# A graph attention layer on one core: the one-hot that expands q is built by GpSimd, two double steps ahead of its use

## The chip, the cores and the metric

The kernel runs on one core of a Trainium2 chip. The metric is device time in microseconds (us), the median of several executions. A profile is one further execution, taken by the hardware profiler; its span runs from the first to the last instruction. Engines: PE is TensorE (PEld its weight loads), DVE is VectorE, ACT is ScalarE, POOL is GpSimd, SP is SyncE.

## What is computed

The reference is one graph attention layer over 6250 nodes and 100000 edges, the edges sorted by destination, with feed-forward part and layer norms behind it:

```python
q, k, v = ((h @ W).reshape(n, H, DK) for W in (Wq, Wk, Wv))          # n 6250, H 8, DK 64
e = jnp.einsum('ehd,ehd->eh', k[src], q[dst]) / np.sqrt(DK)
m = jax.ops.segment_max(e, dst, num_segments=n)
ex = jnp.exp(e - m[dst])
z = jax.ops.segment_sum(ex, dst, num_segments=n)
a = jax.ops.segment_sum((ex / z[dst])[:, :, None] * v[src], dst, num_segments=n)
x = _layernorm(h + a.reshape(n, DM) @ Wo, ln1_g, ln1_b)
f = jax.nn.relu(x @ W1 + b1) @ W2 + b2
return _layernorm(h + _layernorm(x + f, ln2_g, ln2_b))
```

## The kernel before

It has three stages. The first computes q, k and v for 49 blocks of 128 nodes, keeps q in SBUF (`q_blk`) and writes k and v as rows of a table `kv_tab` in DRAM. The second walks over the edges, and the third applies `Wo`, the norms and the feed-forward part block by block.

The change lies in the second stage. The edges are cut into 440 steps (`STEPS`) of 256 edges, each step belonging to one block of destination nodes. For each step:

- GpSimd issues two indirect DMAs (`gathers`, L478), each of which brings the k and v rows of 128 edges into a slot of `ring`. They run `LEAD` = 3 steps ahead. They wait until the slot's old v has been summed by TensorE (semaphore `step_summed`).
- A one-hot `oh` (partition = node of the block, column = edge) is built by comparing `locb`, the edges' node numbers broadcast over all partitions, with the partition's own number (`iota_col`). One instruction makes the one-hots of two steps, 128 x 512 elements; two steps together are a double step. `locb` comes by a DMA on SP's queue (L427) into one of two buffers, which waits until the one-hot of two double steps before has been built. `oh` has `OH` = 4 step slots.
- TensorE multiplies `oh` with the block's q (`expand`, L509), so that each edge has its q row in PSUM (`ps_qx`). VectorE multiplies it with k (`product`, L622, in place in `ring`), and VectorE (L628) and ScalarE (L590) sum it by head to scores `est`.
- `LAG` = 8 steps later VectorE (L718) and ScalarE (L573) weight v, TensorE sums it by node (L558, into `ps_a`) with a second one-hot `oht` that VectorE builds (L615), and VectorE adds `ps_a` to the block's running sum (`add`, L695).

Every five steps (a batch) the running maxima of the softmax are worked out, mainly by VectorE: `local_scans` (L637 to L641), `row_scans` (L646 to L657), `maxima` (L663 to L675), `factors` (L680) and `rescale` (L687); GpSimd adds one small one-hot `Am` (`open_node`, L485).

No scheduler is at work: each engine's program is written out by hand in the order in which it runs, and engines wait for one another by semaphores. In VectorE's loop an iteration is: product, on even iterations the one-hot of the step two ahead (L610), what the batch needs, L718, L687 where due, L695, L615, L628. GpSimd's loop holds `open_node` where due and the two gathers of the step three ahead.

Of the kernel before, what the change touches and what calls it, by code (L numbers as in the profile page):

```python
# [12 lines left out]
STEPS = TILES + BLOCKS - 1  # L13
# [12 lines left out]
OH = 4  # L26
# [19 lines left out]
def program(nc, a, out):  # L46
    f32, bf16, i32 = mybir.dt.float32, mybir.dt.bfloat16, mybir.dt.int32
    ALU, ACT, AX = mybir.AluOpType, mybir.ActivationFunctionType, mybir.AxisListType
# [3 lines left out]
    def sb(name, shape, dt=f32):  # L52
        return ctx.enter_context(nc.sbuf_tensor(name, shape, dt))

    def sem(name):
        return ctx.enter_context(nc.semaphore(name))

    def wait(eng, s, n):

        if not isinstance(n, int) or n > 0:  # L60
            eng.wait_ge(s, n)
            if eng is nc.gpsimd and not isinstance(n, int):
                eng.nop(nofuse=True)

    def load8(eng, regs, table, at):

        n = min(8, STEPS - at)
        eng.load(regs[:n], table[0:1, at:at + n])
        return [eng.snap(r, min_val=0, max_val=BLOCKS - 1) for r in regs[:n]]
# [12 lines left out]
    with ctx:  # L82
        R = sb("R", [P, (BLOCKS + 1) * W])
        ring = sb("ring", [P, LANES, UNITS, W])
        oh = sb("oh", [P, OH, 2, P])
        locb = sb("locb", [P, 2, 4 * P], bf16)
# [21 lines left out]
        iota_col = sb("iota_col", [P, 1])  # L108
# [265 lines left out]
        def v_at(s):  # L374
            l, o = (2 * s) % LANES, (2 * s) // LANES % (UNITS - 1)
            return lanes[:, l:l + 2, o * W:(o + 1) * W].rearrange("p a (h d) -> p a h d", h=HEADS)

        def row_at(n):
            l, o = n % LANES, n // LANES % (UNITS - 1)
            return lanes[:, l, o * W:o * W + ROW]  # L380
# [9 lines left out]
        s_loc = [sem(f"loc_in{i}") for i in range(2)]  # L390
        s_mask = [sem(f"batch_masks_in{i}") for i in range(2)]
        s_res = [sem(f"batch_resets_in{i}") for i in range(2)]
        s_oh, s_qx, s_mul, s_redd, s_reda = (sem(n) for n in ("onehot_ready", "q_expanded", "product_ready",
                                                              "vector_heads_summed", "scalar_heads_summed"))
# [13 lines left out]
        def stage(it, after):  # L408

            b = it - after  # L410
            return b // G - 1 if b >= G and b % G == 0 and b // G <= BATCHES else None

        with nc.psum_tensor("ps_qx", [P, 2, 2, D], f32) as ps_qx, \
# [52 lines left out]
            @block.gpsimd  # L466
            def _(pool):
                bound = pool.to_reg(BLOCKS * P - 1)

                def gathers(s):  # L470
                    for n in (2 * s, 2 * s + 1):
                        b = n // J
                        if n % J == 0:
                            wait(pool, s_idx[b % 3], 16 * (b // 3 + 1))
                        wait(pool, s_redd, s - KEEP_K + 1)
                        wait(pool, s_reda, s - KEEP_K + 1)
                        wait(pool, s_pv, s - KEEP_V + 1)
                        pool.indirect_dma_start(out=row_at(n), out_offset=None, in_=kv_tab,  # L478
                                                in_offset=bass.IndirectOffsetOnAxis(ap=idx[:, b % 3, n % J:n % J + 1], axis=0),
                                                bounds_check=bound, oob_is_err=False).then_inc(s_g[n % GS], 16)  # L480

                def open_node(b):
                    wait(pool, s_mask[b % 2], 16 * HEADS * (b // 2 + 1))
                    wait(pool, s_F, b)
                    nc.gpsimd.tensor_scalar(Am[0:ROWS, :], iota_row[0:ROWS, :],  # L485
                                            masks[0:ROWS, b % 2].bitcast(f32)[:, LOC0 // 2:LOC0 // 2 + 1], None,
                                            ALU.is_equal).then_inc(s_am, 1)

                for s in range(LEAD):
                    gathers(s)  # L490
                for it in range(STEPS + LAG):
                    b = stage(it, 1)
                    if b is not None:
                        open_node(b)
                    if it + LEAD < STEPS:
                        gathers(it + LEAD)
# [105 lines left out]
            def _(dve):  # L602
                v = nc.vector
                regs = [dve.alloc_register(f"dve_blk{u}") for u in range(8)]

                def onehot(s):
                    c = s // 2
                    wait(dve, s_loc[c % 2], 16 * (c // 2 + 1))
                    wait(dve, s_qx, s - OH + 2)
                    v.tensor_scalar(oh[:, s % OH:s % OH + 2].rearrange("p s a w -> p (s a w)"), locb[:, c % 2],  # L610
                                    iota_col[:, 0:1], None, ALU.is_equal).then_inc(s_oh, 2)

                def turned_onehot(u):
                    wait(dve, s_pv, u - 1)
                    v.tensor_tensor(oht[:, u % 2], iota_row[:].unsqueeze(1).to_broadcast([P, 2, P]),  # L615
                                    loc_t[:, 2 * u:2 * u + 2].unsqueeze(2).to_broadcast([P, 2, P]), ALU.is_equal).then_inc(s_oht, 1)

                def product(s):
                    wait(dve, s_qx, s + 1)
                    for n in (2 * s, 2 * s + 1):  # L620
                        wait(dve, s_g[n % GS], 16 * (n // GS + 1))
                    v.tensor_tensor(k_at(s), ps_qx[:, s % 2], k_at(s), ALU.mult).then_inc(s_mul, 1)  # L622
# [9 lines left out]
                def local_scans(b):  # L632
                    m = masks[0:ROWS, b % 2]
                    wait(dve, s_eT, b + 1)
                    wait(dve, s_mask[b % 2], 16 * HEADS * (b // 2 + 1))
                    wait(dve, s_w, b)
                    v.tensor_tensor(Xe[0:ROWS, 0:P], ps_m[0:ROWS, 0:P], m[:, INV:INV + P], ALU.add).then_inc(s_X, 1)  # L637
                    wait(dve, s_X, b + 1)
                    v.tensor_tensor_scan(Fm[0:ROWS, 1:P + 1], m[:, SEG:SEG + P], Xe[0:ROWS, 0:P], -BIG, ALU.add, ALU.max).then_inc(s_ends, 1)
                    wait(dve, s_ends, 2 * b + 1)  # L640
                    v.tensor_tensor_scan(Gm[0:ROWS, ::-1], m[:, SEG + P:SEG - 1:-1], Fm[0:ROWS, ::-1], -BIG, ALU.add, ALU.max).then_inc(s_ends, 1)  # L641
# [35 lines left out]
                def factors(b):  # L677
                    wait(dve, s_fe, b + 1)
                    wait(dve, s_F, b)
                    v.scalar_tensor_tensor(selF[0:ROWS, :], sel[0:ROWS, :], df[0:ROWS, 1:2], sel[0:ROWS, :],  # L680
                                           ALU.mult, ALU.subtract).then_inc(s_sel, 1)
# [8 lines left out]
                def add(u, blk):  # L690
# [3 lines left out]
                    wait(dve, s_resc, u // G + 1)  # L694
                    v.scalar_tensor_tensor(to, to, keep_t[:, u:u + 1], ps_a[:, :, 0:W // 2], ALU.mult, ALU.add).then_inc(s_acc, 1)  # L695

                onehot(0)
                for it in range(STEPS + LAG + 1):
                    s, u, r = it, it - LAG, it - LAG - 1
                    if s < STEPS:  # L700
                        product(s)
                    if s % 2 == 0 and s + 2 < STEPS:
                        onehot(s + 2)
                    b = stage(it, 0)
                    if b is not None:
                        local_scans(b)
                    b = stage(it, 1)
                    if b is not None:
                        maxima(b)
                    b = stage(it, 2)  # L710
                    if b is not None:
                        factors(b)
                    if 0 <= u < STEPS:
                        j = 2 * u % J
                        wait(dve, s_wts, u // G + 1)
                        vd = v_at(u)[:, :, 0:W_DVE, :]
                        wd = wts[:, u // G % 2, :].rearrange("p (h j) -> p j h", h=HEADS)[:, j:j + 2, 0:W_DVE]
                        v.tensor_tensor(vd, vd, wd.unsqueeze(3).to_broadcast([P, 2, W_DVE, DZ]), ALU.mult).then_inc(s_wd, 1)  # L718
                    if 0 <= r < STEPS:
                        if r % 8 == 0:  # L720
                            blk = load8(dve, regs, blk_steps, r)
                        if r % G == 0:
                            rescale(r // G, blk[r % 8])
                        add(r, blk[r % 8])
                    if 0 <= u + 1 < STEPS:
                        turned_onehot(u + 1)
                    if s < STEPS:
                        sums(s)
                    b = stage(it, 0)
                    if b is not None:  # L730
                        row_scans(b)
# [309 lines left out]
```

## Time and profile before

| | |
|---|---|
| median of 3 runs | 2923.97 us (2923.93 to 2927.92) |
| the profiled execution | 2927.14 us, of which the span is 2925.4 us |
| busy over the span | PE 90%, DVE 79%, ACT 70%, POOL 43% |
| first stage | to about 520 us |
| second stage (steps) | about 520 to 2475 us |
| third stage | about 2475 to the end |

A row of the list of instructions in order of time (the timeline) gives start, duration, engine, line, operation, output and inputs, and in brackets idle time of the engine before it and what ended it. Starts on one engine are closer together than the durations, since instructions overlap a little; what an instruction costs its engine is read from start to start.

### The profile page before, as it was taken

How to read it: one execution, taken by the hardware profiler on the slowest of the kernel's cores; microseconds unless marked ns; L12 is line 12 of the kernel's file. 1: busy time of each engine (PE TensorE's matmuls, PEld its weight loads, DVE VectorE, ACT ScalarE, POOL GpSimd, SP SyncE). 2: the span in 40 equal slices, each digit the busy share in tenths (PEclk: the TensorE clock that was granted, in tenths of full speed). 3: DMA queues.
4: the chain of work that ended last, by engine and by line, in shares of the span. 5: the costliest groups of instructions: out<-in, count | busy, mean ns of one | idle time of the engine just before them, and what ended most of it. 6: DMA issues, size and time to landing. Idle time of an engine off the chain costs nothing. (4 is left out here: it accounts for less than half of the span.)

```text
span 2925.4 us, 46063 instructions
## 1 busy us (share of the span) xinstructions
PE 2634.8 (90%) x9132; PEld 1512.2 (52%) x9132; DVE 2323.8 (79%) x4683; ACT 2034.7 (70%) x11420; POOL 1259.7 (43%) x1193
## 2 busy tenths in 40 slices
PE   9999999788888888888888888888888887999997
PEld 4444444355555555555555555555555555555554
DVE  3000000699999999999999999999999997799997
ACT  1111111688998998998998998998998997444443
POOL 1000000555555555555555555555555552466555
PEclk9999999999999999999999999999999999999999
DMA  4242221777777777777777777778777774233332
GB/s 143 83 94 77 79 76 69 254 234 231 232 233 232 231 245 231 234 233 230 233 237 238 232 235 230 231 237 241 232 235 228 233 236 155 76 93 94 93 97 75
DMA packets 230592, 541.22 MB, mean 185 GB/s; under 512 B 58851, under 2 KB 94820, under 8 KB 230350
## 3 DMA queue, kind: packets, MB, share of 16 engines
q0 software_dynamic: 127040, 415.93, 44.8%
q1 hardware_dynamic: 102158, 120.64, 14.9%
q10 hardware_dynamic: 1152, 2.10, 0.2%
q8 instruction: 69, 1.13, 0.2%
q14 instruction: 173, 1.42, 0.2%
HBM read 548.67 MB, written 40.54 MB: 201 GB/s over the span
## 5 line engine op out<-in xcount | busy, mean ns | idle before, releaser
L478 POOL DMA_INDIRECT ring<-kv_tab,idx x880 | 942.6, 1071 | 1387.7 <-PE ps_a L558 757.3
L558 PE MATMUL ps_a<-ring,oht 128*128 128x260 f32 x3520 | 869.7, 390 | 233.1 <-DVE R L695 230.7
L590 ACT ACTIVATE ring<-ring 128x64 f32<-128x64 f32 x3520 | 843.9, 243 | 144.6 <-DVE ring L622 144.4
L558 PEld LDWEIGHTS ps_a<-ring,oht 128*128 128x128 f32 x3520 | 645.2, 190 | 563.4 <-issue 484.9
L573 ACT ACTIVATE ring<-ring,wts 128x65 f32<-128x65 f32 x3520 | 885.6, 337 | 0.0
L509 PE MATMUL ps_qx<-R,oh 128*128 x1760 | 851.8, 607 | 14.1 <-DVE oh L610 9.5
L590 ACT ACTIVATION_READ_ACCUMULATOR ring<-ring 128x1 f32 x3520 | 666.7, 189 | 0.0
L622 DVE TENSOR_TENSOR ring<-ps_qx,ring 128x1024 f32<-128x1024 f32 x440 | 530.5, 1206 | 9.0 <-PE ps_qx L509 5.0
L509 PEld LDWEIGHTS ps_qx<-R,oh 128*128 128x128 f32 x1760 | 308.2, 191 | 253.8 <-issue 233.4
L610 DVE TENSOR_SCALAR oh<-locb,iota_col 128x512 f32<-128x512 bf16 x220 | 103.9, 472 | 327.6 <-DMA locb<-loc_d 326.7
L695 DVE SCALAR_TENSOR_TENSOR R<-R,keep_t,ps_a 128x520 f32 x440 | 329.0, 748 | 24.8 <-PE ps_a L558 11.3
L718 DVE TENSOR_TENSOR ring<-ring,wts 128x520 f32<-128x520 f32 x440 | 300.6, 683 | 0.0
L628 DVE TENSOR_REDUCE est<-ring 128x8 f32<-128x512 f32 x440 | 297.8, 677 | 0.1
L233 PE MATMUL ps_v<-ring 128*128 128x512 f32 x392 | 179.0, 599 | 6.0 <-DMA ring<-in_wv 5.9
L814 PE MATMUL ps_o<-ring 128*128 128x512 f32 x392 | 182.3, 609 | 1.6 <-ACT ring L891 1.6
L615 DVE TENSOR_TENSOR oht<-iota_row,loc_t 128x256 f32<-128x256 bf16 x440 | 182.3, 414 | 0.0
L233 PE MATMUL ps_q<-ring 128*128 128x512 f32 x392 | 176.2, 592 | 0.0
L233 PE MATMUL ps_k<-ring 128*128 128x512 f32 x392 | 176.2, 592 | 0.0
L855 ACT ACTIVATE Fm<-Fm,eps 128x1 f32<-128x1 f32 x147 | 43.3, 295 | 146.4 <-DVE Fm L934 146.0
L256 ACT ACTIVATE ring<-ps_v 128x512 f32<-128x512 f32 x49 | 29.3, 597 | 143.7 <-PE ps_v L233 143.6
L233 PEld LDWEIGHTS ps_v<-ring 128*128 128x128 f32 x392 | 74.7, 192 | 99.3 <-issue 95.7
L261 ACT ACTIVATE R<-ps_q 128x512 f32<-128x512 f32 x49 | 29.3, 597 | 139.0 <-PE ps_q L233 139.0
(136 smaller groups left out, 2371.4 us busy)
## 6 DMA issues: line engine op xcount, KB each, us to landing
locb<-loc_d SPq DMA_DIRECT2D x220, 128.0 KB, 4.1
kv_tab<-ring SPq DMA_DIRECT2D x49, 516.0 KB, 2.7
ring<-in_x SPq DMA_DIRECT2D x98, 256.0 KB, 2.7
ring<-kv_tab,idx POOLq DMA_INDIRECT x880, 5.4
ring<-in_xt SPq DMA_DIRECT2D x49, 256.0 KB, 2.6
out<-ring SPq DMA_DIRECT2D x48, 256.0 KB, 3.0
masks<-row_d SPq DMA_DIRECT2D x704, 10.1 KB
resrow<-res_d SPq DMA_DIRECT2D x176, 0.3 KB
```

The lines of the kernel that those rows point to most:

```text
L233: last = nc.tensor.matmul(ps[:, t % 2, :], xt[:, t % 3, c, :], w[:, c, :], start=(c == 0), stop=(c == KC - 1))
L478: pool.indirect_dma_start(out=row_at(n), out_offset=None, in_=kv_tab, in_offset=bass.IndirectOffsetOnAxis(ap=idx[:, b % 3, n % J:n % J + 1 ...
L509: ins = nc.tensor.matmul(ps_qx[:, s % 2, n, :], oh[:, s % OH, n, :], q_blk[:, ds(blk[s % 8], 1), 0:D].rearrange("p a w -> p (a w)"), start ...
L558: ins = nc.tensor.matmul(ps_a[:, n, 0:W // 2], oht[:, u % 2, i, :], vv[:, i, 4 * n:4 * n + 4, :].rearrange("p h d -> p (h d)"), start=(i = ...
L573: ins = nc.scalar.activation(vv[:, i, h, :], vv[:, i, h, :], ACT.Copy, scale=wts[:, u // G % 2, h * J + j + i:h * J + j + i + 1])
L590: ins = nc.scalar.activation(prod, prod, ACT.Copy, accum_out=est[:, s // G % 2, h, j + i:j + i + 1])
L615: v.tensor_tensor(oht[:, u % 2], iota_row[:].unsqueeze(1).to_broadcast([P, 2, P]), loc_t[:, 2 * u:2 * u + 2].unsqueeze(2).to_broadcast([P, ...
L622: v.tensor_tensor(k_at(s), ps_qx[:, s % 2], k_at(s), ALU.mult).then_inc(s_mul, 1)
L628: v.tensor_reduce(est[:, s // G % 2].rearrange("p h j -> p j h")[:, j:j + 2, 0:SUM_DVE], k_at(s)[:, :, 0:SUM_DVE * DK].rearrange("p a (h d ...
L695: v.scalar_tensor_tensor(to, to, keep_t[:, u:u + 1], ps_a[:, :, 0:W // 2], ALU.mult, ALU.add).then_inc(s_acc, 1)
L718: v.tensor_tensor(vd, vd, wd.unsqueeze(3).to_broadcast([P, 2, W_DVE, DZ]), ALU.mult).then_inc(s_wd, 1)
L814: ins = nc.tensor.matmul(ps_o[:], aT[p][:, c * P:(c + 1) * P], wo[c], start=(c == 0), stop=(c == KC - 1))
```

## The change

The function `onehot` moves from VectorE's program to GpSimd's, with the same shape, data and waits (`loc_in` for `locb`, `q_expanded` for the slot of `oh`). GpSimd calls it once before the first gathers and then in each even iteration, ahead of `open_node` and of the gathers. VectorE's program loses its 220 calls.

```diff
@@ GpSimd's program
+                def onehot(s):
+                    c = s // 2
+                    wait(pool, s_loc[c % 2], 16 * (c // 2 + 1))
+                    wait(pool, s_qx, s - OH + 2)
+                    nc.gpsimd.tensor_scalar(oh[:, s % OH:s % OH + 2].rearrange("p s a w -> p (s a w)"), locb[:, c % 2],
+                                            iota_col[:, 0:1], None, ALU.is_equal).then_inc(s_oh, 2)
+
...
+                onehot(0)
                 for s in range(LEAD):
                     gathers(s)
                 for it in range(STEPS + LAG):
+                    if it % 2 == 0 and it + 2 < STEPS:
+                        onehot(it + 2)
                     b = stage(it, 1)
                     if b is not None:
                         open_node(b)
@@ VectorE's program (the function itself goes too)
-                onehot(0)
                 for it in range(STEPS + LAG + 1):
                     s, u, r = it, it - LAG, it - LAG - 1
                     if s < STEPS:
                         product(s)
-                    if s % 2 == 0 and s + 2 < STEPS:
-                        onehot(s + 2)
```

GpSimd in the middle of the second stage, one batch, before; in brackets are the semaphores that a row waits for:

```order
L485 TENSOR_SCALAR Am<-iota_row,masks 80x128 [waits rescale_factors_done,batch_masks_in0]
L478 DMA ring<-kv_tab,idx 128x1032 [waits step_summed,scalar_heads_summed,vector_heads_summed] x2
L478 DMA ring<-kv_tab,idx 128x1032 [waits scalar_heads_summed,step_summed,vector_heads_summed,index_columns_in2]
L478 DMA ring<-kv_tab,idx 128x1032 [waits step_summed,scalar_heads_summed,vector_heads_summed] x7
L485 TENSOR_SCALAR Am<-iota_row,masks 80x128 [waits rescale_factors_done,batch_masks_in1]
```

The same engine after the change:

```order
L486 TENSOR_SCALAR oh<-locb,iota_col 128x512 [waits q_expanded,loc_in1]
L492 TENSOR_SCALAR Am<-iota_row,masks 80x128 [waits rescale_factors_done,batch_masks_in0]
L478 DMA ring<-kv_tab,idx 128x1032 [waits step_summed,scalar_heads_summed,vector_heads_summed] x2
L478 DMA ring<-kv_tab,idx 128x1032 [waits scalar_heads_summed,step_summed,vector_heads_summed,index_columns_in2]
L478 DMA ring<-kv_tab,idx 128x1032 [waits step_summed,scalar_heads_summed,vector_heads_summed]
L486 TENSOR_SCALAR oh<-locb,iota_col 128x512 [waits q_expanded,loc_in0]
```

A one-hot now stands after every fourth gather, and in every other batch directly ahead of `Am` (now L492).

VectorE in two iterations of the second stage, the second an even one, before:

```order
L718 TENSOR_TENSOR ring<-ring,wts 128x2x260
L695 ISA
L695 SCALAR_TENSOR_TENSOR R<-R,keep_t,ps_a 128x520
L615 TENSOR_TENSOR oht<-iota_row,loc_t 128x256
L628 TENSOR_REDUCE est<-ring 128x2x4
L622 TENSOR_TENSOR ring<-ps_qx,ring 128x2x512
L610 TENSOR_SCALAR oh<-locb,iota_col 128x512
L718 TENSOR_TENSOR ring<-ring,wts 128x2x260
L687 ISA
```

And after (the lines of this engine stand 3 further down in the new file):

```order
L718 TENSOR_TENSOR ring<-ring,wts 128x2x260
L698 ISA
L698 SCALAR_TENSOR_TENSOR R<-R,keep_t,ps_a 128x520
L618 TENSOR_TENSOR oht<-iota_row,loc_t 128x256
L631 TENSOR_REDUCE est<-ring 128x2x4
L625 TENSOR_TENSOR ring<-ps_qx,ring 128x2x512
L718 TENSOR_TENSOR ring<-ring,wts 128x2x260
L690 ISA
```

The one-hot between the product and the weighting is gone; nothing else on VectorE has another place.

## Rows read from the trace of the kernel before

**Rows 1.** Busy time by stretch, 1500 to 2000 us: stretch, length, engines' busy us, clock, DMA.

```profile
1500.00:2000.00 500.00, 440.93 (x1597) 270.98 (x1597) 489.57 (x944) 449.81 (x2797) 257.68 (x252) 1.00 0.77 236
```

**Rows 2.** Groups by line, 700 to 2400 us: busy us, mean ns, idle before and its releasers.

```profile
L478 POOL DMA_INDIRECT ring<-kv_tab,idx x773 | 829.6, 1073 | 817.6 <-PE ps_a L558 681.3 <-issue 128.7 <-DVE est L628 4.0
...
L558 PE MATMUL ps_a<-ring,oht 128*128 128x260 f32 x3096 | 762.2, 389 | 200.4 <-DVE R L695 198.7
...
L610 DVE TENSOR_SCALAR oh<-locb,iota_col 128x512 f32<-128x512 bf16 x193 | 91.1, 472 | 0.0
```

**Rows 3.** Timeline, DVE: the additions that begin and end one stretch of ten steps.

```profile
1499.44 0.75 DVE L695 SCALAR_TENSOR_TENSOR R<-R,keep_t,ps_a 128x520 f32 x1
...
1543.45 0.74 DVE L695 SCALAR_TENSOR_TENSOR R<-R,keep_t,ps_a 128x520 f32 x1
```

**Rows 4.** Timeline, DVE and POOL, place C: the one-hot and its neighbours.

```profile
1524.21 0.48 DVE L610 TENSOR_SCALAR oh<-locb,iota_col 128x512 f32<-128x512 bf16 x1
1524.60 0.69 DVE L718 TENSOR_TENSOR ring<-ring,wts 128x520 f32<-128x520 f32 x1
...
1522.98 1.00 POOL L478 DMA_INDIRECT ring<-kv_tab,idx  x1 [0.30 <-issue]
```

**Rows 5.** Timeline, DVE: a batch's first scan step where no one-hot stands ahead.

```profile
1510.37 0.29 DVE L637 TENSOR_TENSOR Xe<-ps_m,masks 80x128 f32<-80x128 f32 x1 [0.22 <-PE ps_m L522]
```

**Rows 6.** Timeline, third stage: a POOL instruction and the DVE one beside it.

```profile
2600.28 1.46 DVE L999 TENSOR_SCALAR ring<-ring,Fm 128x512 f32<-128x512 f32 x1
...
2600.18 1.27 POOL L907 TENSOR_TENSOR ring<-ring 128x512 f32<-128x512 f32 x1 [2.94 <-DVE ring L992]
```

**Rows 7.** One line's instructions (L999, L973, L953 in turn): ns min/median/max.

```profile
L999 DVE TENSOR_SCALAR ring<-ring,Fm x49: 539/1454/1461, 2525.7 to 2917.8; 128x512 f32<-128x512 f32 x49
...
L973 DVE TENSOR_TENSOR ring<-R,Xe x49: 682/927/932, 2489.2 to 2889.7; 128x512 f32<-128x512 f32 x49
...
L953 DVE TENSOR_TENSOR ring<-ps_f,ring x49: 691/692/693, 2511.2 to 2908.4; 128x512 f32<-128x512 f32 x49
```

**Rows 8.** Timeline, second stage: a weighting and a gather that starts just behind it.

```profile
1517.40 0.69 DVE L718 TENSOR_TENSOR ring<-ring,wts 128x520 f32<-128x520 f32 x1
...
1517.46 1.50 POOL L478 DMA_INDIRECT ring<-kv_tab,idx  x1 [0.30 <-issue]
```

**Rows 9.** One line's instructions, L485 (POOL): ns min/median/max, shape.

```profile
L485 POOL TENSOR_SCALAR Am<-iota_row,masks x88: 609/622/635, 548.3 to 2447.7; 80x128 f32<-80x128 bf16 x88
```

**Rows 10.** Groups of POOL by shape, whole span: busy us, mean ns.

```profile
L907 POOL TENSOR_TENSOR ring<-ring 128x512 f32<-128x512 f32 x49 | 62.5, 1276 | 143.3 <-DVE ring L992 143.3
...
L294 POOL MEMSET ring<- 128x3072 f32 x1 | 2.7, 2663 | 24.0 <-DVE ring L358 24.0
```

**Rows 11.** Timeline, place B: DVE's row scans; POOL's gather and `Am`.

```profile
1514.15 0.31 DVE L655 TENSOR_TENSOR_SCAN carry<-resrow,datarow 1x80 f32<-1x80 f32 x1
1514.39 0.29 DVE L657 TENSOR_TENSOR_SCAN carry<-resrow,datarow 1x80 f32<-1x80 f32 x1
...
1512.30 0.99 POOL L478 DMA_INDIRECT ring<-kv_tab,idx  x1 [0.30 <-issue]
1513.33 0.62 POOL L485 TENSOR_SCALAR Am<-iota_row,masks 80x128 f32<-80x128 bf16 x1
```

**Rows 12.** Timeline, place A: DVE's one-hot and weighting; POOL's gather.

```profile
1505.50 0.47 DVE L610 TENSOR_SCALAR oh<-locb,iota_col 128x512 f32<-128x512 bf16 x1
1505.89 0.69 DVE L718 TENSOR_TENSOR ring<-ring,wts 128x520 f32<-128x520 f32 x1
...
1504.40 0.99 POOL L478 DMA_INDIRECT ring<-kv_tab,idx  x1 [0.30 <-issue]
```

**Rows 13.** Timeline, start of the second stage, DVE and POOL.

```profile
525.35 0.49 DVE L610 TENSOR_SCALAR oh<-locb,iota_col 128x512 f32<-128x512 bf16 x1 [326.67 <-DMA locb<-loc_d]
529.80 1.23 DVE L622 TENSOR_TENSOR ring<-ps_qx,ring 128x1024 f32<-128x1024 f32 x1 [3.97 <-PE ps_qx L509]
...
520.46 0.99 POOL L478 DMA_INDIRECT ring<-kv_tab,idx  x1 [466.55 <-DMA idx<-src_d]
```

More of the change, by code:

```diff
@@ L604, in _ @@
                 regs = [dve.alloc_register(f"dve_blk{u}") for u in range(8)]
[L606 to L611, printed above, removed]
                 def turned_onehot(u):
```

## The prediction

> **What bounds the kernel now.** Only the second stage changes, so I read its busy times first. From 1500 to 2000 us VectorE is busy 489.6 of 500 us, TensorE 440.9, ScalarE 449.8, GpSimd 257.7 [rows 1]. The groups by line say who waits for whom: TensorE's sums L558 wait 198.7 us for VectorE's additions, GpSimd's gathers are idle 817.6 us, nearly all of it until TensorE has summed, and the one-hot L610 has no idle time ahead of it [rows 2]. VectorE is the bound, by a margin of some 10% over ScalarE and TensorE. The timeline repeats itself every ten steps: from 1499.44 to 1543.45, 44.01 us, 44 times in 440 steps [rows 3]. I work in this unit.
>
> **What VectorE gives up.** L610 is recorded with 472 ns [rows 2], but what it costs is start to start: 1524.21 to 1524.60, 0.39 us [rows 4]. There are five in ten steps. One of the five saves less: where no one-hot stands ahead of a batch's first scan step, VectorE waits 0.22 us for TensorE's transpose instead [rows 5]; counting the start-up between the two as well, I take 0.09 for that one. The gain is 4 x 0.39 + 0.09 = 1.65 us in ten steps, times 44 about 73 us. TensorE and ScalarE would still be below VectorE (about 42.4 us in ten steps, against 38.8 for TensorE and 39.6 for ScalarE by [rows 1]), so neither takes this back.
>
> **What it costs on the other side: the two engines keep each other out of SBUF.** In the third stage a `tensor_scalar` of VectorE that starts 0.10 us behind a GpSimd instruction of 1.27 us takes 1.46 us [rows 6], where alone it takes 0.54 [rows 7]: it ends 0.29 us after GpSimd's end, which is its own work of 512 elements. L973, with both inputs in SBUF, goes from 0.68 to 0.93 us when it starts late in a GpSimd instruction, while L953, which has one input in PSUM, takes 0.69 in all 49 cases [rows 7]. The other way round, a gather of GpSimd that starts 0.06 us behind the weighting L718 (both inputs in SBUF) takes 1.50 us instead of 1.00 [rows 8]. So whoever starts first holds the other up to its end, and VectorE's instructions with two SBUF inputs are hit: L718, L615, and the scans L655, L657, L639. The product L622, L695 and L687 (one input in PSUM) and the reduction L628 are not.
>
> The Trainium skill, SBUF — State Buffer, section "Who interferes with whom", states this as an exclusive lock on a shared port pair, which also binds a VectorE instruction with two SBUF inputs when the GpSimd instruction reads SBUF; the rows just read agree. It speaks against this change, which trades a VectorE instruction of 0.39 us for a longer GpSimd one that reads SBUF. Without the lock the sum would be the gain alone.
>
> **How long GpSimd's one-hot is (D)** is in no row. The nearest is `Am`, the same operation and types on 128 elements: 0.622 us [rows 9]. 384 elements more cost at least 0.87 ns each, the slope of a memset (2663 ns for 3072), and at most some 2.5 ns, the whole of a two-input `tensor_tensor` (1276 ns for 512) [rows 10]: D is 0.95 to 1.57 us. If all of `Am`'s time grew with its length, D would be 2.49. 
>
> **Where the one-hot falls.** It runs after a pair of gathers, which TensorE's L558 releases, so its start relative to VectorE can be read off: the second gather's end plus 0.04 us (a gather ends at 1512.30 + 0.99 = 1513.29, `Am` starts at 1513.33 [rows 11]). The five places in ten steps:
>
> - Place C [rows 4]: start 1522.98 + 1.00 + 0.04 = 1524.02. With L610 gone L718 would start at 1524.21, after it, and end at 1524.90. It is held to 1524.02 + D and then needs 0.55 for 520 elements: a delay of D - 0.33.
> - Place B [rows 11]: the one-hot takes the place of `Am` at 1513.33, and `Am` comes behind it. The scan L655 (1514.15) is held by the first, L657 by the second: the end of both is near 1513.33 + D + 0.66 + 0.17, instead of 1514.39 + 0.29. Delay D - 0.5.
> - Place A [rows 12]: start 1504.40 + 0.99 + 0.04 = 1505.43, L718 without L610 at 1505.50. A tie: the steps ahead are shorter now, and TensorE, which releases the gathers, then comes later by up to 0.1 us. If GpSimd is first, the delay is D - 0.1; if VectorE is, GpSimd waits and nothing is lost. I take one half.
> - At the other two the hold lies under L622 and costs nothing while D stays below about 1.5.
>
> With D = 1.25: 0.92 + 0.75 + 0.57 = 2.24 us lost against 1.65 gained, net +0.6 us in ten steps, about +26 us.
>
> **The start.** The first gathers begin at 520.46 and no longer go first: ahead of them stands a one-hot that waits for `locb`, which arrives at 525.35 [rows 13]. They move to 525.35 + 1.25, 6.1 us later; the first product (529.80) moves by somewhat less, since it was waiting for the other chain. I add 5 us; the bounds are 0 and 6.
>
> **What costs nothing.** GpSimd's load in ten steps is 20 gathers of 1.07 + 0.30 us, two `Am` and five one-hots, about 35 of 44 us. The gathers behind a one-hot wait for L558 anyway; in place C the next one would be late by some tenths, and there are three steps (13 us) between issue and use. The one-hot is ready over a step before TensorE wants it. The wait on `q_expanded` is for a step already past when GpSimd comes to it. On SP the load of `locb` waits for the one-hot of two double steps before, which now comes no later. Cover gone, any of these would show as VectorE waiting in L622 for a DMA.
>
> **Sum:** 2924 - 73 + 99 + 5 = 2955 us (from the profiled execution, 2927.14, it would be 2958; it lies at the upper end of the three runs).
>
> **The rivals.**
> - The hold is short: D 0.95, and VectorE wins at place A. Lost 0.62 + 0.45, net -0.6 in ten steps, -26 + 5: about 2903. In between, with D near 1.25 and place A always won, the result is about 2928, no change or hardly one. This mechanism has its turning point at D = (1.65 + 0.83) / 2 = 1.24 with place A won, and at 0.86 with it always lost; beyond these the change is slower. For it: the memset's slope. Against: comparisons on GpSimd do more than write.
> - No hold that matters, because VectorE's order drifts until the one-hot lies under L622 everywhere: the full gain, 2924 - 73 + 5 = 2856. For it: engines that wait for one another do settle into a rhythm. Against: the gathers follow TensorE, TensorE follows L695 [rows 2], so VectorE sets the phase of GpSimd's work itself, and the same pattern comes back every ten steps [rows 3].
> - D is long, 2.0 or more: places A, B and C cost 1.9 + 1.5 + 1.7, the other two 0.8 together, net +4.2, about 3115. For it: the proportional reading of `Am`.
> - GpSimd becomes the bound by late gathers: it would need a D above 2.5, since it has 9 us free in ten steps.
>
> **How the numbers follow.** The forecast (slower, D 1.1 to 1.6, its own range 2930 to 3025) has 0.53; the short hold 0.22 (0.15 faster, 0.07 unchanged); a standstill near 2924 from the forecast's lower edge 0.05; the full gain 0.08; long D and late gathers 0.12. With D = 1.57 and place A lost, +97 + 6 gives 3027; with D = 0.95, 2903, and a little of the full gain below. The range is 2895 to 3030. Faster by over 0.2% has 0.23, within 0.2% (about what a measurement of this kernel can tell from no change) 0.12, slower 0.65.
>
> **What would show it.** In the profile after: the mean of the GpSimd one-hot (1.25); L718 no longer 0.69 us throughout but about 1.6 us in one or two of ten; L655 or L657 longer in every second batch; L622 and L695 unchanged; ten steps in 44.6 us; the first gather near 526.6. The prediction is wrong if L718 keeps its time, if D lies outside 0.95 to 1.57, or if VectorE shows waits for gathers.

## The result and the profile after

| | before | after |
|---|---|---|
| median | 2924.79 us (2923.93 to 2927.92, 4 runs) | 2877.64 us (2873.97 to 2879.87, 4 runs) |
| ratio, 95% interval | | 0.9836 (0.9819 to 0.9853) |
| span of the profiled execution | 2925.4 us | 2878.1 us |

The change is faster by 1.6%, where I had forecast 1.1% slower. Of the busy times by stretch, the row that answers to [rows 1] (columns as there):

```profile
1500.00:2000.00 500.00, 452.35 (x1641) 278.31 (x1639) 486.81 (x913) 464.46 (x2896) 378.46 (x318) 1.00 0.77 241
```

VectorE is still the bound, at 486.8 of 500 us, but more steps now fit into the stretch: TensorE's busy time grew from 440.9 to 452.4 us. GpSimd went from 257.7 to 378.5. The groups by line answer to [rows 2], here from 700 to 2350 us (there to 2400):

```profile
L478 POOL DMA_INDIRECT ring<-kv_tab,idx x774 | 834.9, 1079 | 397.7 <-PE ps_a L568 194.0 <-issue 147.7 <-PE ps_qx L519 30.5
...
L568 PE MATMUL ps_a<-ring,oht 128*128 128x260 f32 x3095 | 761.0, 389 | 155.2 <-DVE R L698 149.6
...
L486 POOL TENSOR_SCALAR oh<-locb,iota_col 128x512 f32<-128x512 bf16 x193 | 362.7, 1879 | 7.5
```

GpSimd's one-hot takes 1.88 us on average, and GpSimd's gathers still have 397.7 us of idle time. The single lines give the spread (ns, min/median/max), over the same stretch:

```profile
L486 POOL TENSOR_SCALAR oh<-locb,iota_col x193: 1580/1730/2354, 705.0 to 2341.7; 128x512 f32<-128x512 bf16 x193
...
L718 DVE TENSOR_TENSOR ring<-ring,wts x387: 666/686/716, 703.4 to 2349.1; 128x520 f32<-128x520 f32 x194
...
L618 DVE TENSOR_TENSOR oht<-iota_row,loc_t x386: 407/415/901, 704.8 to 2347.0; 128x256 f32<-128x256 bf16 x193
```

These three rows overturn the forecast. GpSimd's instruction is as long as the upper bound said (1.58 us undisturbed), but VectorE's weighting L718 never takes more than 0.72 us, and that L718 keeps its time was the first of the signs by which the prediction was to be wrong. Only L618 (L615 before) is at times long. Added up over every VectorE instruction in the loop that is more than 0.03 us above its line's median, VectorE was held for 12.7 us in 440 steps, 10.6 of it in L618 and nearly all the rest in the scans of the batches (L642, L644, L658, L660); before the change there was no such instruction.

Place C, which answers to [rows 4], in the timeline after:

```profile
1541.69 0.69 DVE L718 TENSOR_TENSOR ring<-ring,wts 128x520 f32<-128x520 f32 x1
...
1541.49 2.33 POOL L486 TENSOR_SCALAR oh<-locb,iota_col 128x512 f32<-128x512 bf16 x1
```

GpSimd starts 0.20 us ahead of L718, as predicted (0.19). But L718 keeps its 0.69 us and GpSimd's one-hot becomes 0.75 us longer: here GpSimd waits for VectorE. Place A looks the same, with L718 0.07 us behind:

```profile
1523.92 0.68 DVE L718 TENSOR_TENSOR ring<-ring,wts 128x520 f32<-128x520 f32 x1
...
1523.85 2.18 POOL L486 TENSOR_SCALAR oh<-locb,iota_col 128x512 f32<-128x512 bf16 x1
```

At place B the scan starts 0.67 us behind the one-hot and keeps its 0.31 us:

```profile
1532.04 0.31 DVE L658 TENSOR_TENSOR_SCAN carry<-resrow,datarow 1x80 f32<-1x80 f32 x1
...
1531.37 1.58 POOL L486 TENSOR_SCALAR oh<-locb,iota_col 128x512 f32<-128x512 bf16 x1
```

Where VectorE does lose, it looks like this (place E, one of the two that the prediction had left free):

```profile
1514.85 0.61 DVE L618 TENSOR_TENSOR oht<-iota_row,loc_t 128x256 f32<-128x256 bf16 x1
...
1515.18 1.72 POOL L486 TENSOR_SCALAR oh<-locb,iota_col 128x512 f32<-128x512 bf16 x1
```

L618 loses 0.2 us, though GpSimd's instruction goes on until 1516.90. It is a VectorE instruction that had started 0.33 us ahead of GpSimd's.

**Where the 47.3 us between the two spans went.** The additions L695 (L698 after) mark the loop. First and last of the 440, before and after, from the single-line view:

```profile
L695 DVE SCALAR_TENSOR_TENSOR R<-R,keep_t,ps_a x440: 736/746/758, 562.8 to 2486.5; 128x520 f32 x147
```

```profile
L698 DVE SCALAR_TENSOR_TENSOR R<-R,keep_t,ps_a x440: 736/746/758, 566.0 to 2434.4; 128x520 f32 x147
```

The first comes 3.2 us later (the timeline has 562.81 and 565.97), the loop is 55.3 us shorter (1923.7 against 1868.4), and what follows the last addition is 4.8 us longer (438.9 against 443.7). 3.2 - 55.3 + 4.8 = -47.3. The last term goes with TensorE's clock, at least in part. The busy times by stretch, 10 us each behind the last addition, before and then after (the eighth column is the granted clock; 1.00 is 2.4 GHz, 0.50 is 1.2 GHz):

```profile
2486.50:2496.50 10.00, 7.25 (x26) 4.68 (x27) 3.90 (x7) 3.88 (x8) 1.27 (x1) 0.66 0.17 52
2496.50:2506.50 10.00, 7.02 (x19) 3.30 (x18) 2.92 (x8) 2.19 (x4) 2.53 (x2) 0.83 0.18 54
```

```profile
2434.40:2444.40 10.00, 7.12 (x24) 4.81 (x25) 3.87 (x7) 3.88 (x8) 1.26 (x1) 0.60 0.17 52
2444.40:2454.40 10.00, 7.02 (x17) 3.45 (x16) 2.92 (x8) 2.19 (x4) 2.53 (x2) 0.67 0.18 53
```

In both, TensorE was only in part busy at the end of the loop; after the change it came back to full speed later. Over the first 40 us of the third stage the clock was 0.87 before and 0.79 after:

```profile
2486.50:2526.50 40.00, 34.28 (x140) 20.75 (x140) 21.88 (x53) 15.84 (x34) 12.38 (x10) 0.87 0.19 59
```

```profile
2434.40:2474.40 40.00, 34.13 (x125) 20.38 (x126) 19.06 (x45) 14.19 (x29) 11.37 (x9) 0.79 0.17 53
```

Some 3 of the 4.8 us arise in this stretch: the sixth block of the third stage gets to VectorE's product L973 43.9 us behind the last addition before, and 46.8 after (L976 there). The other 2 us come in little by little over the next 400 us, at a clock of 1.00, and no run explains them. In the second experiment, with 0.87 over the first 40 us as before the change, the third stage is still 2.7 us longer (441.6).

### The profile page after: what moved, and what is told of

Same layout as the page of the kernel before. It is cut to its first block and busy times, and to the rows that moved or that the text cites. A ratio compares the mean times of both kernels' runs of the same rounds, so it can differ in the third digit from the quotient of the medians.

```text
span 2878.1 us, 46063 instructions
## 1 busy us (share of the span) xinstructions
PE 2633.5 (92%) x9132; PEld 1514.1 (53%) x9132; DVE 2259.5 (79%) x4463; ACT 2034.3 (71%) x11420; POOL 1675.6 (58%) x1413
## 5 line engine op out<-in xcount | busy, mean ns | idle before, releaser
L625 DVE TENSOR_TENSOR ring<-ps_qx,ring 128x1024 f32<-128x1024 f32 x440 | 531.2, 1207 | 343.0 <-DMA ring<-kv_tab,idx 340.8
L486 POOL TENSOR_SCALAR oh<-locb,iota_col 128x512 f32<-128x512 bf16 x220 | 411.6, 1871 | 476.9 <-DMA locb<-loc_d 468.3
L698 DVE SCALAR_TENSOR_TENSOR R<-R,keep_t,ps_a 128x520 f32 x440 | 329.0, 748 | 24.8 <-PE ps_a L568 11.2
L718 DVE TENSOR_TENSOR ring<-ring,wts 128x520 f32<-128x520 f32 x440 | 300.8, 684 | 0.0
L618 DVE TENSOR_TENSOR oht<-iota_row,loc_t 128x256 f32<-128x256 bf16 x440 | 193.1, 439 | 0.0
L907 POOL TENSOR_TENSOR ring<-ring 128x512 f32<-128x512 f32 x49 | 62.5, 1276 | 145.2 <-DVE ring L992 145.2
```

The lines of the kernel that those rows point to most:

```text
L486: nc.gpsimd.tensor_scalar(oh[:, s % OH:s % OH + 2].rearrange("p s a w -> p (s a w)"), locb[:, c % 2], iota_col[:, 0:1], None, ALU.is_equal ...
```

## The experiments

Four kernels ran. Each starts from the changed kernel.

### A probe: what of a GpSimd instruction keeps VectorE out

A block between the second and the third stage, cut to its core; `A`, `B`, `C` are tiles of 512 f32 elements:

```diff
+            def _(dve):
+                for kind, width, count in phases:
+                    wait(dve, s_pp, n)
+                    for i in range(count):
+                        if kind == "two":
+                            ins = v.tensor_tensor(to, A[:, 0:width], B[:, 0:width], ALU.add)
+                        else:
+                            ins = v.tensor_scalar(to, A[:, 0:width], 2.0, None, ALU.mult)
+                        if i == 3:
+                            ins.then_inc(s_pd, 1)
...
+            def _(pool):
+                for n, kind in enumerate(kinds):
+                    wait(pool, s_pd, n + 1)
+                    if kind == "onehot":
+                        ins = g.tensor_scalar(C, locb[:, 0], iota_col[:, 0:1], None, ALU.is_equal)
+                    elif kind == "f32":
+                        ins = g.tensor_scalar(C, A, iota_col[:, 0:1], None, ALU.is_equal)
+                    elif kind == "const":
+                        ins = g.tensor_scalar(C, locb[:, 0], 3.0, None, ALU.is_equal)
+                    else:
+                        ins = g.tensor_tensor(C, A, B, ALU.add)
```

> The changed kernel with a probe between its second and third stage: VectorE runs short instructions back to back, and GpSimd starts one instruction in the midst of them, in 15 phases (VectorE with two SBUF inputs of 64 elements against GpSimd's one-hot, the same on f32, the same with a constant, and a two-input addition, two phases each; VectorE with one input in a two-port form against the one-hot and the addition, two each; two inputs of 160 elements against the one-hot, two; of 8 elements, one). Theory A (only the head of GpSimd's one-hot keeps VectorE out): against the one-hot at most one VectorE instruction of a phase is long, by under 0.5 us, those behind it keep their own time although GpSimd still runs. Theory B (my prediction: it holds to its end): one instruction per phase is long by about GpSimd's whole time, 1.6 us, and none runs beside it. Theory C (VectorE goes first whatever GpSimd does): no VectorE instruction is long, and GpSimd's instruction is, also with the two-input addition. Theory D (it depends on the number of GpSimd's inputs): against the addition one VectorE instruction is held for 1.3 us, against the one-input comparisons none. The two-port form of VectorE is held to the end by the addition under A, B and D, as in the third stage.

The first phase in the timeline: L754 is VectorE's `tensor_tensor`, L772 GpSimd's one-hot.

```profile
2434.81 0.63 DVE L754 TENSOR_TENSOR ring<-oht,oh 128x64 f32<-128x64 f32 x1
...
2434.58 1.66 POOL L772 TENSOR_SCALAR oh<-locb,iota_col 128x512 f32<-128x512 bf16 x1 [38.27 <-DVE ring L754]
```

Each kind of phase but the last stands in it twice, and the two agree within 0.02 us in VectorE's instructions, all in one execution. One VectorE instruction, 0.23 us behind GpSimd's start, takes 0.63 us instead of 0.21; the next starts 0.78 us behind GpSimd's start, and every one from there on takes 0.21, while GpSimd runs on to 1.66. The hold is 0.42 us long, in both phases, with f32 data as with bf16, and it does not grow with VectorE's instruction: with 160 elements one takes 0.73 us instead of 0.32, with 8 elements 0.58 instead of 0.15.

```profile
2477.84 0.73 DVE L754 TENSOR_TENSOR ring<-oht,oh 128x160 f32<-128x160 f32 x1
...
2484.72 0.58 DVE L754 TENSOR_TENSOR ring<-oht,oh 128x8 f32<-128x8 f32 x1
...
2484.57 1.60 POOL L772 TENSOR_SCALAR oh<-locb,iota_col 128x512 f32<-128x512 bf16 x1 [1.47 <-DVE ring L754]
```

In this last phase the held one started 0.15 us behind GpSimd. With a constant for the pointer scalar the hold is as long and falls on the instruction that starts 0.11 us behind (L776); against the two-input addition it is another size (L778):

```profile
2448.72 0.63 DVE L754 TENSOR_TENSOR ring<-oht,oh 128x64 f32<-128x64 f32 x1
...
2448.61 1.53 POOL L776 TENSOR_SCALAR oh<-locb 128x512 f32<-128x512 bf16 x1 [1.84 <-DVE ring L754]
...
2455.74 1.28 DVE L754 TENSOR_TENSOR ring<-oht,oh 128x64 f32<-128x64 f32 x1
...
2455.63 1.30 POOL L778 TENSOR_TENSOR oh<-oht,oh 128x512 f32<-128x512 f32 x1 [1.98 <-DVE ring L754]
```

Beside the addition one VectorE instruction takes 1.28 us and none runs until GpSimd is done. So Theory B holds for the two-input instruction, and for the one-input comparison Theory A does. The two differ in the kind of instruction as well as in the number of inputs; the probe does not part these, and GpSimd's length was 512 elements throughout. C falls: VectorE is held in every one of these phases. D said that a one-input comparison holds nothing, which is 0.42 us off.

The two-port `tensor_scalar` of VectorE (L756) is a case of its own:

```profile
2464.30 0.60 DVE L756 TENSOR_SCALAR ring<-oht 128x64 f32<-128x64 f32 x1
...
2470.40 1.29 DVE L756 TENSOR_SCALAR ring<-oht 128x64 f32<-128x64 f32 x1
...
2463.85 1.96 POOL L772 TENSOR_SCALAR oh<-locb,iota_col 128x512 f32<-128x512 bf16 x1 [2.75 <-DVE ring L756]
```

Beside the addition it is held for about 1.1 us, as expected, and the addition takes 1.58 us instead of 1.30. Beside the one-hot it is held for 0.42 us like the two-input form and then goes on in bursts, and GpSimd's instruction is lengthened to 1.96 us, so the two then make each other wait; how they share stays open.

### GpSimd's work taken away

```diff
                 def onehot(s):
...
+                    out, pair = oh[:, s % OH:s % OH + 2].rearrange("p s a w -> p (s a w)"), locb[:, c % 2]
+                    if s >= OH:
+                        out, pair = out[:, 0:2], pair[:, 0:2]
+                    nc.gpsimd.tensor_scalar(out, pair, iota_col[:, 0:1], None, ALU.is_equal).then_inc(s_oh, 2)
```

> GpSimd compares only 2 of the 512 columns after the first four steps (the one-hots of the first steps stay in place, so q is expanded wrongly): the change without GpSimd's work, but with its queue, waits and start. Theory A: VectorE's instructions were held for about 12 us in 387 steps after the change, so this run is 10 to 15 us below it, 2863 to 2868 us, and ten steps take 42.4 us. Theory B, that the one-hot's length is what costs the rest of the 73 us: the same figure, but then VectorE's held time in the changed kernel should be made of whole holds, which it is not. If something else holds the changed kernel (TensorE, ScalarE): no difference, 2878.

Measured: 2865.1 us (2862.89 to 2865.34), ratio to before 0.9791 (0.9776 to 0.9806). The additions at the ends of ten steps (L700 here):

```profile
1502.97 0.75 DVE L700 SCALAR_TENSOR_TENSOR R<-R,keep_t,ps_a 128x520 f32 x1
...
1545.30 0.75 DVE L700 SCALAR_TENSOR_TENSOR R<-R,keep_t,ps_a 128x520 f32 x1
```

42.33 us here. Over the whole loop, from the first addition to the last:

```profile
L700 DVE SCALAR_TENSOR_TENSOR R<-R,keep_t,ps_a x440: 737/746/757, 564.9 to 2421.5; 128x520 f32 x147
```

This is 1856.6 us, or 42.29 in ten steps, where the changed kernel has 1868.4 (42.56) and the one before 1923.7 (43.82). VectorE's held time falls from 12.7 to 0.4 us. GpSimd's one-hot work thus costs 0.27 us in ten steps, 11.8 us in the loop, and the 12.3 us of held time that went away account for it. This kernel computes wrong scores, since most of `oh` is not renewed; no other instruction changes. The row of the small comparison also sizes the fixed part of GpSimd's instruction:

```profile
L489 POOL TENSOR_SCALAR oh<-locb,iota_col x195: 291/303/1106, 703.2 to 2348.8; 128x2 f32<-128x2 bf16 x195
```

0.30 us for 2 elements, 0.62 for 128 (on 80 partitions) [rows 9], 1.58 for 512: 2.5 ns an element throughout. That TensorE or ScalarE had become the bound falls too, since the loop did get shorter.

### A two-input instruction in the place of the one-hot

```diff
-                    nc.gpsimd.tensor_scalar(oh[:, s % OH:s % OH + 2].rearrange("p s a w -> p (s a w)"), locb[:, c % 2],
-                                            iota_col[:, 0:1], None, ALU.is_equal).then_inc(s_oh, 2)
+                    nc.gpsimd.tensor_tensor(oh[:, s % OH:s % OH + 2].rearrange("p s a w -> p (s a w)"), locb[:, c % 2],
+                                            iota_col[:, 0:1].to_broadcast([P, 4 * P]), ALU.subtract).then_inc(s_oh, 2)
```

> GpSimd's one-hot becomes a two-input subtraction of the same 512 elements (the comparison is left out: oh holds differences). Theory A and C: about as the change, 2870 to 2890 us, VectorE's L718 untouched. Theory D, and with it the mechanism of my prediction: VectorE's weighting L718 or the scans are held to the end of the GpSimd instruction in two or three of ten steps, 2910 to 2960 us.

Measured: 3005.22 us (3004.06 to 3009.43), ratio 1.027 (1.0255 to 1.0286). Slower than both kernels, although this GpSimd instruction is shorter, 1.05 us against 1.58. Places C, E and A:

```profile
1517.71 1.39 DVE L718 TENSOR_TENSOR ring<-ring,wts 128x520 f32<-128x520 f32 x1
...
1517.48 1.05 POOL L486 TENSOR_TENSOR oh<-locb,iota_col 128x512 f32<-128x512 bf16 x1
...
1533.99 1.65 DVE L618 TENSOR_TENSOR oht<-iota_row,loc_t 128x256 f32<-128x256 bf16 x1
...
1534.30 1.05 POOL L486 TENSOR_TENSOR oh<-locb,iota_col 128x512 f32<-128x512 bf16 x1
...
1544.10 1.53 DVE L718 TENSOR_TENSOR ring<-ring,wts 128x520 f32<-128x520 f32 x1
...
1544.01 1.05 POOL L486 TENSOR_TENSOR oh<-locb,iota_col 128x512 f32<-128x512 bf16 x1
```

At C L718 is held until GpSimd's end, 1518.53, and then needs 0.57 us: a delay of 0.70, where the prediction's term D - 0.33 gives 0.72 for D = 1.05. At A, 0.09 us behind GpSimd, it is held in the same way. At E even a VectorE instruction that started 0.31 us ahead of GpSimd's recorded start is held to the end. The loop takes 1998.8 us, 45.53 in ten steps, and VectorE is held for 146.1 us in it: in ten steps 1.46 in L718, 1.52 in L618 and 0.35 in the rest, nearly all scans. With D = 1.05 the prediction's places give 0.72 at C, 0.55 at B and 0.95 at A, and E, which it had left free, adds 1.24 (1.65 - 0.41): 3.5 us in ten steps, against 45.53 - 42.29 = 3.2 measured. That the measured time lies above the 2910 to 2960 us that I had expected of Theory D is explained by E: without some 1.5 us in ten steps, 67 us in all, it would be near 2938.

### The first one-hot behind the first two gathers

```diff
-                onehot(0)
                 for s in range(LEAD):
                     gathers(s)
+                    if s == 0:
+                        onehot(0)
```

> The first one-hot comes behind the first two gathers instead of ahead of them. The first addition of the changed kernel came 3.2 us later than before (565.97 against 562.81). If that is due to the gathers waiting for the first locb: 2 to 4 us less than the change, about 2874.5 us. If the start is covered by the ring's slots filling up anyway: no difference, 2877.6.

Measured: 2876.33 us (2873.43 to 2877.11), ratio to before 0.9827 (0.9814 to 0.9841); the interval overlaps that of the change (0.9819 to 0.9853), so the times don't tell the two apart. The profile speaks for it: the first addition comes 3.0 us earlier than in the changed kernel, and the span is 3.1 us shorter (2875.0). In the other three experiments, which start with the one-hot ahead of the gathers too, the first addition comes at 564.9, 565.1 and 566.7, so one such time is uncertain by about 1 us; 562.95 lies outside them all.

```profile
562.95 0.76 DVE L699 SCALAR_TENSOR_TENSOR R<-R,keep_t,ps_a 128x520 f32 x1
```

Two things were not tried: the one-hot behind the gathers of its iteration, in another phase to VectorE, and a second GpSimd comparison ahead of each one-hot, which would show whether heads or lengths are paid for in the loop itself. So it is not shown that the change's good result is independent of where its one-hots fall. By the probe's hold of 0.42 us, five one-hots that all fell badly would cost up to 2.1 us in ten steps (an estimate), more than the 1.53 gained.

## Why the prediction was wrong

**The bound and the gain: right, a little too large.** VectorE was and is the bound. The prediction gave 1.65 us in ten steps for the five L610; with GpSimd's work taken away the loop gained 43.82 - 42.29 = 1.53, some 67 us where the prediction had 73.

**How long the hold is: wrong, and this is the step that turned the sign.** The prediction read [rows 6, 7] as "whoever starts first holds the other up to its end". Each of those rows has a two-input `tensor_tensor` of GpSimd. The change adds a one-input comparison, and the probe shows that this one holds VectorE for 0.42 us, whether VectorE's instruction has 8, 64 or 160 elements, and then lets it run beside the rest of its 1.6 us. Even if all three places A, B and C had lost 0.42 us each, 1.26 us in ten steps (an estimate), the 1.65 us of the prediction would have outweighed it. The trace of before had hardly a row that could have told: `Am`, the same one-input comparison, ran beside VectorE instructions with at most one SBUF input (L628, L646) in 80 of 88 batches. For two-input instructions the mechanism was right; the third experiment put one in and the predicted loss came.

**Who wins at places C and A: wrong.** The prediction had GpSimd hold L718 at C, and at A in half of the cases. L718 starts 0.01 to 0.23 us behind the one-hot 82 times in the loop; it keeps its own time each time, and the one-hot ends 1.42 to 1.44 us behind L718's end. So GpSimd waits for VectorE, and C and A cost nothing. Why VectorE is not held there stays open. That it got in before GpSimd's claim is one reading; but in the probe an instruction that started 0.15 us behind the one-hot was held, and L718 at 0.20 is not. That the short hold was already over is the other: at E, in 49 of the 50 held L618 between 700 and 2350 us, L618 ends 0.28 to 0.31 us behind the one-hot's recorded start, whether it had started 0.17 or 0.60 us ahead of it. In the third experiment it needs 0.29 us once GpSimd is done. By these figures the hold at E ends at about the recorded start, and L718 at A and C comes behind that.

**Which places cost: wrong.** The sum had A, B and C, and left E free. VectorE's held time after the change is 10.6 of 12.7 us in L618, that is at E. Place B, for which the sum had 0.75, costs nothing as a rule. Measured for all places together: 0.27 us in ten steps, where the prediction had 2.24.

**D: mis-sized, and it didn't matter.** I took 1.25 us, from bounds of 0.95 and 1.57; undisturbed it is 1.58, by the slope of 2.5 ns that I had used as the ceiling. With D = 1.58 the prediction's own formula would have given 1.25 at C, 1.08 at B and 0.74 for the half of A, 2992 us in all, and been further off.

**The Trainium skill's rule.** SBUF — State Buffer, section "Who interferes with whom", was cited for an exclusive lock held for the whole instruction. The two-input instructions agree with it: the addition in the probe (1.28 us) and the subtraction in the third experiment (1.39 us). The one-input comparison doesn't: VectorE's two-input instructions ran beside it from 0.78 us on, while it lasted 1.66. Here the measurement decides. The estimate from the Trainium skill, GPSIMD Engine Reference, section 3.1, 0.77 us, was half of the 1.58 measured.

**The start: right in kind, 3.2 us for 5.** The first gather starts at 525.09, 4.6 us later than before, where the prediction had 6.1: it had taken 525.35 for the arrival of `locb`, and the one-hot now starts at 523.35. The first product starts at 532.00, 2.2 us later. The fourth experiment takes 3.0 of the 3.2 us away.

**The third stage: not foreseen.** It became 4.8 us longer; TensorE's clock, 0.79 over its first 40 us instead of 0.87, goes with some 3 of them.

**What hides the rest: right.** GpSimd stayed below its limit, with 397.7 us of idle time ahead of its gathers, and between 700 and 2350 us VectorE's product L625 has no idle time before it.

In sum, for ten steps: predicted 1.65 gained and 2.24 lost, measured 1.53 and 0.27. The rival closest to the result was the full gain at 2856 us; its reason (VectorE's order drifting under L622) was not the one that the runs show, since the phase stayed as predicted (0.20 us at C for 0.19) and the hold was short.

## What to carry to other kernels

When work moves from VectorE to GpSimd, ask what kind of GpSimd instruction it becomes before asking how long: a one-input comparison of 1.58 us cost VectorE at most 0.5 us at a time and 0.27 us in ten steps, a two-input subtraction of 1.05 us cost 3.2 us in ten steps in the same place. Take the price of contention only from rows in which both instructions have the form that the new code will have; where no such row exists, a probe of a few instructions gives it. Where two engines start within 0.2 us of each other, the recorded starts don't say who goes first.

## What the runs showed of the hardware beyond expectation

- A one-input GpSimd comparison of 512 elements holds a two-input VectorE instruction for 0.42 us and then lets it run; among instructions of 64 elements it falls on the one 0.23 us behind its start with a pointer scalar, and on the one 0.11 us behind with a constant.
- A long VectorE instruction that starts within 0.23 us of the comparison makes it wait: 1.58 us becomes 2.14 to 2.35 behind one L718, 1.42 to 1.44 us from L718's end on.
- GpSimd's hold can begin ahead of its recorded start: L618 was held at place E although it had started 0.31 us (two-input instruction) or 0.33 us (one-hot) before GpSimd's. In the probe, where GpSimd had been idle, VectorE instructions that started ahead of it were not held.
